# Second attention layer: the first slot in two parts by key heads

## The edit

The first slot is cut into two parts: key heads 0 and 1, and key heads 2 and 3, each with its own maxima (8 units each), its own shift and its own four pairs. The second slot is the third part. The shifted queries of the first part go to a tile of their own (`q1_first`), since the second part's scores still read the unshifted ones. The pairs of a part stand beside the score units of the next. The feed-forward's second product is issued one piece at a time behind score units 4 to 11, in another bank, and its copy by ScalarE follows the first exponential. The filler products among and behind the first slot's last units are gone. Exponentials have eight buffers, and the weightings go in the order `WEIGHED`. The two score units at the head of a part go ahead of the shift of the part before. VectorE's sum of input and feed-forward stands behind all maxima. One more tile is zeroed at the start.

```diff
@@ -66,17 +66,20 @@
 
 
 KEYS1 = (4, 2)
-NATS = [(n, g, kv, 4 // KEYS1[n]) for n in range(SLOTS1) for g in range(G) for kv in range(0, GH, 4 // KEYS1[n])]
-NATS_OF = [[u for u, x in enumerate(NATS) if x[0] == n] for n in range(SLOTS1)]
-PAIRS = [(n, [((2 * k + a) % GH, k // 2) for a in range(2)]) for n in range(SLOTS1) for k in range(2 * KEYS1[n])]
-FIRST_PAIR = [min(q for q, p in enumerate(PAIRS) if p[0] == n) for n in range(SLOTS1)]
+PARTS = ((0, 0, 2), (0, 2, 4), (1, 0, 4))
+NATS = [(n, g, kv, 4 // KEYS1[n]) for n, k0, k1 in PARTS for g in range(G) for kv in range(k0, k1, 4 // KEYS1[n])]
+NATS_OF = [[u for u, x in enumerate(NATS) if x[0] == n and k0 <= x[2] < k1] for n, k0, k1 in PARTS]
+PAIRS = ([(p, [(2 * p + a, j) for a in range(2)]) for p in range(2) for j in range(KEYS1[0])]
+         + [(2, [((2 * k + a) % GH, k // 2) for a in range(2)]) for k in range(2 * KEYS1[1])])
+FIRST_PAIR = [min(q for q, x in enumerate(PAIRS) if x[0] == p) for p in range(len(PARTS))]
 NP1 = len(PAIRS)
-PROBS = 4
-
-
-SMALL = ["qkv", "shift 0", "shift 1", "sum 0", "context 0", "final 0", "sum 1", "context 1", "final 1"]
-SMALL_AT = {4: ["shift 1"], 10: ["sum 0"], 11: ["context 0"]}
-FFN_AFTER = {5: 0, 11: 1}
+PROBS = 8
+
+WEIGHED = [q for j in range(KEYS1[0]) for q in (j, KEYS1[0] + j)] + list(range(2 * KEYS1[0], NP1))
+
+
+SMALL = ["qkv", "shift 0", "shift 1", "shift 2", "sum 0", "context 0", "final 0", "sum 1", "context 1", "final 1"]
+FFN_FROM = 4
 
 
 def spans(*widths):
@@ -225,8 +228,11 @@
         nat_q = nat[:, 0:SLOTS1, 0:G, :]
         q1_st = q_st[:, 0:SLOTS1, :]
         k1_st = k_st[:, :, 0:S]
-        nm1 = [nm[:, :, :, :].rearrange("p a b c -> p (a b) c"), sb("nm1", [P, G, P])[:, :, :]]
-        prob1 = [prob[:, 0, :], prob[:, 1, :]] + [w[:, 0:2, :].rearrange("p a f -> p (a f)") for w in (w2_f, w1_f)]
+        nm1 = [sb("nm_a", [P, G, P])[:, :, :], sb("nm_b", [P, G, P])[:, :, :],
+               nm[:, :, :, :].rearrange("p a b c -> p (a b) c")]
+        q1_first = sb("q1_first", [P, S], F32R)
+        prob1 = ([prob[:, 0, :], prob[:, 1, :]] + [w[:, 0:2, :].rearrange("p a f -> p (a f)") for w in (w2_f, w1_f, prod)]
+                 + [sb(f"prob1_{n}", [P, 1024])[:, :] for n in range(3)])
         pvs = gate_b[:, 0, :]
         outs = gate_b[:, 1, 0:SLOTS1 * D].rearrange("p (n d) -> p n d", n=SLOTS1)
 
@@ -273,7 +279,7 @@
 
         PV1_BANK, SMALL_BANK, NAT_BANK, T_BANK = 0, 1, 2, 4
         PV1_OF = (PV1_BANK, NAT_BANK)
-        FFN_BANK = T_BANK + 3
+        FFN_BANK = PV1_BANK
 
         def bank(i):
             return ps[:, i, :]
@@ -286,6 +292,9 @@
 
         def by_head(t):
             return t.rearrange("p (i c) -> p i c", c=RW)
+
+        def shifted(p):
+            return q1_first[:, :] if p == 0 else q1_st[:, PARTS[p][0], :]
 
         def queries(tile):
             return QT if tile < NQ - 1 else LAST
@@ -301,7 +310,7 @@
             a = T_BANK + 2 * (q % 2)
             return ps[:, a:a + 2, :]
 
-        N_ZEROED = 13
+        N_ZEROED = 14
 
         def split_count(s, f):
 
@@ -376,6 +385,7 @@
             g.memset(k_st[:, :, 0:WIN].bitcast(F32), 0.0).then_inc(zeroed, 1)
             g.memset(k_st[:, :, WIN + S:KS].bitcast(F32), 0.0).then_inc(zeroed, 1)
             g.memset(nm[:, :, :, :], 0.0).then_inc(zeroed, 1)
+            g.memset(nm1[0], 0.0).then_inc(zeroed, 1)
             g.memset(nm1[1], 0.0).then_inc(zeroed, 1)
             g.memset(vals1[:, :, :], 1.0).then_inc(zeroed, 1)
             g.memset(scaled[:, :], 0.0).then_inc(zeroed, 1)
@@ -539,12 +549,10 @@
                                      ).then_inc(f_done, 1)
             act.wait_ge(stack1_full, 4)
             copy(q1_st[:, 1, :], ps[:, PV1_BANK, :]).then_inc(stack1_act, 1)
-            act.wait_ge(ffn_full, 1)
-            copy(ffn_s[:, :], bank(FFN_BANK)[:, 0:SLOTS1 * P]).then_inc(ffn_read, 1)
 
             def weighted(n):
 
-                act.wait_ge(pv1_full, FIRST_PAIR[n] + 2 * KEYS1[n])
+                act.wait_ge(pv1_full, (2 * KEYS1[0], NP1)[n])
                 if n:
 
                     act.wait_ge(small_full, SMALL.index("sum 0") + 1)
@@ -554,10 +562,13 @@
                 act.wait_ge(t1_full, q + 1)
                 if q >= PROBS:
 
-                    act.wait_ge(pv1_full, q - PROBS + 1)
+                    act.wait_ge(pv1_full, WEIGHED.index(q - PROBS) + 1)
                 nc.scalar.activation(prob1[q % PROBS], t_pair(q).rearrange("p a c -> p (a c)"), ACT.Exp, scale=SCALE
                                      ).then_inc(exp1_done, 1)
-                if q == FIRST_PAIR[1] + 1:
+                if q == 0:
+                    act.wait_ge(ffn_full, 1)
+                    copy(ffn_s[:, :], bank(FFN_BANK)[:, 0:SLOTS1 * P]).then_inc(ffn_read, 1)
+                if q == FIRST_PAIR[2] + 1:
                     weighted(0)
             weighted(1)
 
@@ -896,10 +907,11 @@
                 v.tensor_reduce(mx[:, n, :].rearrange("p (g k) -> p g k", g=G)[:, g, k:k + m], nat_view(u), AX.X, ALU.max, negate=True
                                 ).then_inc(max1_done, 1)
 
-            def shift_parts(n):
-                m = mx[:, n, :].rearrange("p (g k) -> p g k", g=G)
-                dve.wait_ge(max1_done, NATS_OF[n][-1] + 1)
-                rows = nm1[n].rearrange("p g (i c) -> p g i c", c=RW)
+            def shift_parts(p):
+                n, k0, k1 = PARTS[p]
+                m = mx[:, n, :].rearrange("p (g k) -> p g k", g=G)[:, :, k0:k1]
+                dve.wait_ge(max1_done, NATS_OF[p][-1] + 1)
+                rows = nm1[p].rearrange("p g (i c) -> p g i c", c=RW)[:, :, k0:k1, :]
                 link(v.tensor_copy(rows[:, :, :, SHIFT_AT].bitcast(F32R), m))
                 v.tensor_tensor(rows[:, :, :, SHIFT_AT + 1], m, rows[:, :, :, SHIFT_AT], ALU.subtract
                                 ).then_inc(nm1_ready, 1)
@@ -910,7 +922,7 @@
                 what, n = (what.split() + ["0"])[:2]
                 n = int(n)
                 if what == "shift":
-                    ins = v.tensor_tensor(q1_st[:, n, :], bank(SMALL_BANK), q1_st[:, n, :].bitcast(F32), ALU.add)
+                    ins = v.tensor_tensor(shifted(n), bank(SMALL_BANK), q1_st[:, PARTS[n][0], :].bitcast(F32), ALU.add)
                 elif what == "sum":
                     total = bank(SMALL_BANK)[:, 0:H * VW].rearrange("p (g k d) -> p g k d", g=G, d=VW)
                     r = rs[:, :].rearrange("p (g k) -> p g k", g=G)
@@ -924,25 +936,21 @@
                     ins = v.tensor_tensor(outs[:, n, :], bank(SMALL_BANK)[:, 0:D], x_sel[:, n, :], ALU.add)
                 ins.then_inc(small_read, 1)
 
-            for u in NATS_OF[0]:
-                maxima(u)
-            shift_parts(0)
-
-            small("shift 0")
-            for q in range(NP1):
-                for u in NATS_OF[1][2 * q:2 * q + 2]:
+            for p in range(len(PARTS)):
+                for u in NATS_OF[p][1 if p else 0:]:
                     maxima(u)
-                if q == 3:
-                    shift_parts(1)
-                if q == 5:
-                    dve.wait_ge(x2_ready, 1)
-                    for n in range(SLOTS1):
-                        ins = choose(x_sel[:, n, :], lambda i: x2[:, i, :], n)
-                    link(ins)
-                    dve.wait_ge(ffn_read, 1)
-                    link(v.tensor_tensor(x_sel, ffn_s[:, :].rearrange("p (n d) -> p n d", n=SLOTS1), x_sel, ALU.add))
-                for what in SMALL_AT.get(q, []):
-                    small(what)
+                shift_parts(p)
+                if p + 1 < len(PARTS):
+                    maxima(NATS_OF[p + 1][0])
+                small(f"shift {p}")
+            dve.wait_ge(x2_ready, 1)
+            for n in range(SLOTS1):
+                ins = choose(x_sel[:, n, :], lambda i: x2[:, i, :], n)
+            link(ins)
+            dve.wait_ge(ffn_read, 1)
+            link(v.tensor_tensor(x_sel, ffn_s[:, :].rearrange("p (n d) -> p n d", n=SLOTS1), x_sel, ALU.add))
+            for what in SMALL[-6:-4]:
+                small(what)
             for what in SMALL[-4:]:
                 small(what)
 
@@ -1292,16 +1300,16 @@
                 ins.then_inc(small_full, 1)
 
             def scores1_t(q):
-                n, parts = PAIRS[q]
-                if q == 0:
-                    pe.wait_ge(f_done, FC)
-                elif q == 1:
-                    pe.wait_ge(ffn_read, 1)
-                else:
+                p, parts = PAIRS[q]
+                n = PARTS[p][0]
+                if q == FIRST_PAIR[p]:
+
+                    pe.wait_ge(small_read, SMALL.index(f"shift {p}") + 1)
+                if q >= 2:
                     pe.wait_ge(exp1_done, q - 1)
                 masked = parts[0][1] - (KEYS1[n] - 2)
                 for a, (kv, j) in enumerate(parts):
-                    ins = mm(t_pair(q)[:, a, :], k1_st[:, kv, j * P:(j + 1) * P], q1_st[:, n, :],
+                    ins = mm(t_pair(q)[:, a, :], k1_st[:, kv, j * P:(j + 1) * P], shifted(p),
```

(77 more changed lines are left out.)

## The program it belongs to

```python
x = x + attention0(layernorm(x)) + experts(layernorm(x))
xn = layernorm(x)
q, k, v = rope(xn @ wq), rope(xn @ wk), xn @ wv        # 16, 4 and 4 heads of 8
scores = einsum('bshd,bthd->bhst', q, k) / sqrt(8)     # causal, k and v shared by 4 query heads each
attn = softmax(scores)
x = x + einsum('bhst,bthd->bshd', attn, v) @ wo + relu(xn @ Wq1.T + b1) @ Wq2.T + b2
```

## The kernel as it stood

| what | value |
|---|---|
| time, median of 3 | 227.42 us (227.37 to 228.05) |
| profiled execution, its own time | 227.32 us |
| its span (slowest core; cores 219.5 to 225.5) | 225.5 us |
| TensorE busy | 209.7 us, 93% |
| VectorE busy | 145.0 us, 64% |
| ScalarE busy | 124.0 us, 55% |
| mean granted TensorE clock of the slowest core | 0.974 |
| chain that ended last | TensorE 83%, VectorE 10% |

### Profiler output for the unedited kernel

One profiled execution on the slowest core, in us unless ns is written; L12 is line 12 of the kernel. 1 busy time (PEld: TensorE's weight loads), 2 busy tenths in 40 slices (PEclk: granted clock), 3 DMA queues, 4 the chain that ended last, 5 costly groups with the idle time before them and its releaser, 6 DMA issues.

```text
span 225.5 us, 3670 instructions; the slowest of 8 cores (219.5 to 225.5 us)
## 1 busy us (share of the span) xinstructions
PE 209.7 (93%) x1357; PEld 134.7 (60%) x1357; DVE 145.0 (64%) x361; ACT 124.0 (55%) x191; POOL 42.6 (19%) x52
## 2 busy tenths in 40 slices
PE   8579999899999889999999999999898899899993
PEld 8455776666666546666756755655477766553342
DVE  1637687376788876876776776555456986666012
ACT  2114664467976767779779688674501330064650
POOL 7020210222233222422332332242200000000000
PEclk9965999999999999999999999999999999999998
DMA  6697073111216203115312022010000000000000
GB/s 132 119 359 269 6 307 151 54 55 43 93 48 234 93 0 97 44 52 171 144 61 93 6 90 94 0 49 1 0 0 3 0 0 3 0 0 0 0 3 25
DMA packets 7206, 16.35 MB, mean 72 GB/s; under 512 B 899, under 2 KB 1924, under 8 KB 6676
## 3 DMA queue, kind: packets, MB, share of 16 engines
q1 hardware_dynamic: 6724, 15.50, 20.5%
q10 hardware_dynamic: 464, 0.61, 1.8%
HBM read 15.94 MB, written 0.16 MB: 71 GB/s over the span
## 4 chain that ended last, share of the span: by engine, by line
PE 83%; DVE 10%; issue 4%; DMA 2%
PE ps L1036 19%; PE ps L1012 7%; PE ps L1014 6%; PE ps L1013 6%; PE ps L1268 3%; PE ps L1304 3%; PE ps L1316 3%; PE ps L1103 2%; PE ps L1031 2%; PE ps L1141 2%; PE ps L1127 2%; DVE mx L896 2%; DMA x_in<-in_x 2%; PE ps L1033 2%; PE ps L1123 2%
## 5 line engine op out<-in xcount | busy, mean ns | idle before, releaser
L458 ACT ACTIVATE hid_f<-ps,cols 128x512 f32<-128x512 f32 x64 | 42.1, 677 | 33.0 <-PE ps L1014 33.0
L1036 PE MATMUL ps<-hid_f,w_f 128*128 128x512 f32 x96 | 50.3, 609 | 2.4 <-issue 2.4
L1012 PE MATMUL ps<-xh_t,w_l 128*128 128x512 f32 x64 | 39.8, 622 | 0.0
L447 ACT ACT_TABLE_LOAD x26 | 33.4, 1283 | 0.5
L393 POOL TENSOR_TENSOR w_l<-w_f,w_h 128x512 fp32r<-128x512 f32 x16 | 20.4, 1277 | 69.0 <-ACT w_h L413 69.0
L406 POOL TENSOR_TENSOR acc<-acc,prod 128x512 f32<-128x512 f32 x14 | 17.7, 1267 | 50.6 <-DVE prod L661 50.6
L1014 PE MATMUL ps<-xl_t,w_h 128*128 128x512 f32 x64 | 25.7, 402 | 0.0
L1013 PE MATMUL ps<-xh_t,w_h 128*128 128x512 f32 x64 | 25.6, 401 | 0.0
L1036 PEld LDWEIGHTS ps<-hid_f,w_f 128*128 128x128 f32 x96 | 16.7, 188 | 7.7 <-issue 4.7
L674 DVE TENSOR_TENSOR w_l<-w_f,w_h 128x128 fp32r<-128x128 f32 x16 | 20.1, 1256 | 0.5
L896 DVE TENSOR_REDUCE mx<-ps 128x1 f32<-128x512 f32 (+1 forms) x24 | 15.6, 687 | 6.6 <-PE ps L1270 6.0
(11 more groups left out here) (233 smaller groups left out, 336.4 us busy)
## 6 DMA issues: line engine op xcount, KB each, us to landing
w_f<-in_w SPq DMA_DIRECT2D x32, 256.0 KB, 2.9
gate_b<-gates_scratch SPq DMA_DIRECT2D x4, 1024.0 KB, 5.7
cb<-in_c_b SPq DMA_DIRECT2D x1, 960.0 KB, 11.7
wts<-in_wts SPq DMA_DIRECT2D x1, 672.0 KB
turns<-in_c_rope SPq DMA_DIRECT2D x1, 512.0 KB, 12.7
x_in<-in_x SPq DMA_DIRECT2D x1, 256.0 KB, 3.9
wt_loc<-in_wt_loc ACTq DMA_DIRECT2D x1, 256.0 KB, 5.1
wt_cls<-in_wt_cls SPq DMA_DIRECT2D x1, 256.0 KB, 10.3
```

The costliest lines, as they stand in the source:

```text
L447: nc.scalar.activation(table[:, 1:2], table[:, 0:1], func).then_inc(table_in, 1)
L458: ins = nc.scalar.activation(hid_f[:, u % RING, :], bank(H_BANK + u % 2), ACT.Gelu, bias=b1[:, u:u + 1])
L1012: mm(dst, w1_l[:, s % 2, fs], xh_t[:, :], start=True, stop=False)
L1036: mm(bank(Y_BANK), w2_f[:, s % WBUF, f * P:(f + 1) * P], hid_f[:, u % RING, :], start=f == 0, stop=f == FC - 1).then_inc(chunk_done, 1)
```

## Timing with the edit

Run time went down by 0.72%.

The changed kernel took 225.98 us (225.60 to 226.49, 5 runs) beside 227.44 us (227.37 to 228.27) for the kernel before: a ratio of 0.9928, 95% interval 0.9904 to 0.9952. It is faster by 1.5 us, where 4.9 us had been forecast.

The account below looks back on a forecast made before the run. VectorE's maxima were to pace the first two parts and TensorE the rest, ending the last weighting at 214.1 instead of 219.5; that 5.4 us saving less half a microsecond gave 222.5 us, 8 times in 10 between 220.8 and 224.8.

Parts of the forecast that it names:

- The rival that was named: Hand-overs without filler: TensorE idles near 1 us at each, the clock falls for some 15 us, about 229 us; slower: 0.05.
- five terms of the sum: First score unit to last weighting: stage times summed to an end at 214.1 instead of 219.5, saving 5.4 us.
- Two of the forecast's sums: Running times: second part with its hand-over to about 196.5, third part's maxima beside TensorE's 6.6 us to 203.2.
- The first 8 maxima "now not held up by the feed-forward blocks": First part: maxima start at 181.9 and eight end at 187.4; with the hand-over, transposed scores start at about 189.4.
- "The next part is paced by its 7 remaining maxima (4.8).": Second part: VectorE's 7 remaining maxima, 4.8 us, plus the hand-over set its length, to about 196.5.
- The hand-over "takes 2.0 us": Between a part's last maximum and its first transposed scores: copies, transposes and addition take 2.0 us.
- "Four weightings 2.0.": End of the stretch, behind four masked pairs (3.6 us): four weightings on TensorE take 2.0 us.
- The half microsecond taken off for waits in the score banks: Taken off the 5.4 us saving for unseen waits in the two score banks, giving a forecast of 222.5 us.

## Looking back

### Why the change gave 1.5 us, and why the forecast of 4.9 us was wrong

**The main cause of the outcome.** The measure is the stretch from the first score unit (one product that forms scores of the first slot, and its mask) to the end of the last weighting of the values. It went from 38.06 to 36.20 us, a gain of 1.86 us. This is what makes it up, and what is lost behind it:

- The feed-forward's second product is issued piece by piece behind the score units and no longer in two blocks that held up the maxima. Alone, in the kernel before, that shortens the stretch to 36.92 us, by 1.14 us; the time was 226.53 us, ratio 0.9958. This is most of the net gain.
- All the rest of the change adds only 0.72 us net (36.92 to 36.20 us), because two costs stand against its overlap. The second part's own hand-over from VectorE to TensorE and back (the maxima transposed and added into the queries before any of its transposed scores) costs 1.36 us: with one shift for both parts the stretch was 34.84 us. And the change issues the weightings of the last two pairs one after the other, where the kernel before had them side by side: with the changed kernel's order altered so that they run together the stretch was 35.02 us, so that this costs 1.18 us.
- The overlap itself is therefore worth about 0.72 + 1.36 + 1.18 = 3.3 us. This is an estimate: it supposes that the two costs add up, and no kernel without both was run. With the altered order the rest of the change adds 36.92 - 35.02 = 1.90 us, more than the spreading. What the eight exponential buffers and the new order of the other weightings give by themselves was not measured.
- Behind the stretch 0.2 us on the mean of the cores are lost again, since six of eight cores had the lower granted clock in their last two products (0.58 to 0.81 us instead of 0.50 us).

**The direction was right, and the overlap came.** The forecast was faster, by exponentials that start after 8 maxima instead of 16. The first transposed scores start 9.07 us behind the first score unit instead of 15.72 us. The rival that was named, a granted clock at its lower level for some 15 us, did not come: on the slowest core the granted clock was 1.00 in every stretch up to the last weighting.

**The sizes were wrong, in four of five terms of the sum.** Each part was costed by one engine's busy time. The forecast against the trace after, slowest core:

| from, to | forecast | measured | what was missed |
|---|---|---|---|
| first score unit to the first transposed scores | 8.0 | 9.07 | the first piece and its bias hold up the maxima (0.50 us); two pieces, a bias and a score unit are in TensorE's queue ahead of the transposes (0.5 us) |
| to the second part's first | 7.1 | 7.78 | VectorE's waits for TensorE between the maxima |
| to the last pair of the first slot | 6.7 | 7.35 | slow products: the first two behind the hand-over (0.73 us instead of 0.47 us), score products behind weightings (0.43 us instead of 0.23 us, twice) |
| to the first pair of the second slot | 3.5 | 3.46 | nothing |
| to the end of the last weighting | 7.4 | 8.53 | last two weightings one behind the other (1.0 us); closing sum (1.01 us instead of 0.8 us) |
| sum | 32.7 | 36.19 | 3.5 |

Two of the forecast's sums are also off in themselves: 189.4 + 4.8 + 2.0 gives 196.2 and not 196.5, and 196.5 + 6.6 gives 203.1 and not 203.2. Put right, they would have made the forecast 0.4 us lower still.

- *The first 8 maxima "now not held up by the feed-forward blocks".* This failed in part. The first piece and its bias (0.42 + 0.41 us) stand in front of a score unit, and VectorE waits 0.50 us for it instead of 1.17 us for a block; the eighth maximum ended 6.56 us behind the first score unit instead of the forecast's 6.0 us.
- *"The next part is paced by its 7 remaining maxima (4.8)."* This step failed. A masked pair (two blocks of transposed scores with their causal masks) and its two score units take 1.63 us on TensorE (0.47 + 0.45 us, and 4 products of 0.12 to 0.23 us), and two maxima take 1.37 us, so VectorE waited 0.58, 0.34 and 0.36 us for TensorE in this part. With the first slot's masks left out this part gained only 0.32 us of the 0.90 us taken from TensorE in it: the last four maxima then ran back to back in 2.70 us and TensorE waited for them, while the first two waits stayed. So neither engine's sum alone gives the pace. Behind this part, where TensorE sets the pace, two masks of 0.45 us gave the other 0.90 us.
- *The hand-over "takes 2.0 us".* For the second this was right, 197.86 - 195.77 = 2.09 us from the last maximum to the next transposed scores; taken away, it gave 1.36 us, as other work hid the rest. The first took 190.08 - 187.57 = 2.51 us, as the pieces stood in TensorE's queue ahead of its transposes; with the pieces in two blocks it took 1.97 us.
- *"Four weightings 2.0."* This failed too, and it is the largest single miss: they took 0.98 + 0.96 + 1.03 = 2.97 us. The price is that of the kernel before, where the products of the last two pairs, which write different columns of the array, run side by side: eight products in 0.98 us. A pair's four products alone take as long as the eight of two such pairs, and the change issues the last two pairs' weightings one after the other, the first of them before the last exponential is done. With the order altered so that they run together the stretch fell by 1.18 us and the kernel took 224.77 us, ratio 0.9863. The Trainium skill, "TensorE: Matmul & The Clock Gate", section "Packing small matmuls — row/col tiling", states that products on different column tiles run at the same time, with 2.38 times the speed for three. By that rule, two pairs should cost little more than one, and the trace agrees: 0.98 us against 0.96 to 1.03 us.
- *The half microsecond taken off for waits in the score banks* was the right idea and too small: the five terms together were short by 3.5 us.

### What to carry to other kernels

Ask of a split what its second hand-over costs before counting what it overlaps: transposes, an addition and the slow first products were 1.36 us here, of about 3.3 us (an estimate) that the overlap was worth. Cost a stage where two engines pass buffers back and forth step by step, by what each has to do between two fills, and not by one engine's sum. After reordering, look whether products that ran side by side still do, as their price hangs on it. And before restructuring, look for blocks of unrelated work ahead of the engine that sets the pace, and for small products that could run side by side: spreading ten such pieces gave 1.14 us, bringing two weightings together again 1.18 us, each with an edit of a few lines.

### What was not expected of the hardware

- Four weighting products of 9 by 512 took 0.96 to 1.03 us, and eight of them on four column groups 0.98 us. The weighting of one pair alone wastes half.
- Two products of 512 columns took 0.73 us as the first after a wait of 0.8 us and 0.47 us in a row, both at a granted clock of 1.00, so a wait of TensorE costs 0.26 us more than its length here. With seven filler products in that wait, the last of them done 0.02 us before the two start, they still took 0.73 us: filler did not take this price away.
- In the last few microseconds, with TensorE mostly waiting, the granted clock falls at different moments on different cores of one run: the last two products took 0.50 us on some and up to 0.81 us on others, and in one profile of each kernel only the kernel before had no core above 0.50 us. With thirteen filler products at the hand-overs, some 20 to 30 us earlier, five of eight cores still had it.
